# Second attention in groups of two units, its last norms gathered, loops written out

## What was changed

The loops of the mixture, the second attention and the last feed-forward are written out, so that waits have constant values, and the extra wait in `need` goes. In the second attention the units form groups (0, 1), (2, 3), (4, 5), (6, 7), (8). TensorE first does the pieces and the scores of the next group, piece, scores, piece, scores, and then the weighted sums of the whole group before it. The other engines take pieces and units in the same order. CL and EX get four places in place of three. The norms of the last 32 keys, before with each pair of heads, are computed once per batch behind the last piece of values. The repeated hunks that only replace `Fori` are cut.

```diff
@@ -206,11 +206,8 @@
 
         def batches(eng, body):
 
-            with eng.Fori(0, B // 2 - 1) as i:
-                body(i, 0, True)
-                body(i, 1, True)
-            body(B // 2 - 1, 0, True)
-            body(B // 2 - 1, 1, False)
+            for b in range(B):
+                body(b // 2, b % 2, b + 1 < B)
 
         def warm(function):
 
@@ -221,7 +218,6 @@
 
             for name, value in waits:
                 eng.wait_ge(sem(name), value)
-            eng.wait_ge(s_load, 16)
 
 
 
...
@@ -1323,7 +1319,7 @@
                 pe.wait_ge(sem("m_started"), 1)
                 for j in range(AHEAD):
                     hidden(XM[:, 0, :], j)
-                with pe.Fori(0, B) as i:
+                for i in range(0, B):
                     for q in range(PAIRS):
 
 
...
@@ -1348,7 +1344,7 @@
             @block.scalar
             def _(act):
                 warm(ACT.Gelu)
-                with act.Fori(0, B) as i:
+                for i in range(0, B):
                     for j in range(2 * E0):
 
                         need(act, ("m_h", at(i, 2 * E0, j + 1)), ("m_y", y_at(i, j // 4 + 1 - PAIRS)))
...
@@ -1382,6 +1378,7 @@
 
         S = ExitStack()
         NK = 288
+        RING = 4
         XK = ts("XK", [128, NK], F32R)
         QR = ts("QR", [128, 2, H, NP])
         KA = ts("KA", [128, 2, H, NK])
@@ -1389,8 +1386,8 @@
         K2 = ts("K2", [128, 2, 2 * H + 2])
         VM = ts("VM", [128, 2, 2, H * D])
         VR = ts("VR", [128, 2, 2, D])
-        CL = ts("CL", [128, 3, 2, NP])
-        EX = ts("EX", [128, 3, 2, NP])
+        CL = ts("CL", [128, RING, 2, NP])
+        EX = ts("EX", [128, RING, 2, NP])
         with nc.Block() as block:
             @block.tensor
             def _(pe):
@@ -1438,6 +1435,19 @@
         UN = H + 1
         PAIRS = H // 2
         VT0, VT1, VLAST = PAIRS, PAIRS + 1, PAIRS + 2
+        GROUPS = ((0, 1), (2, 3), (4, 5), (6, 7), (8,))
+        AHEAD = ((0, 1), (2, 3), (VT0, VT1), (VLAST,), ())
+
+        def slot(i, o, u):
+
+            return ((2 * i + o) * UN + u) % RING
+
+        def turns(i, o, k, ahead):
+
+            units = [(o, u) for u in GROUPS[k + 1]] if k + 1 < len(GROUPS) else [(o + 1, u) for u in GROUPS[0]] if ahead else []
+            pieces = AHEAD[k] if ahead else ()
+            n = max(len(units), len(pieces))
+            return [(pieces[m] if m < len(pieces) else None, units[m] if m < len(units) else None) for m in range(n)]
         with nc.Block() as block:
             @block.sync
             def _(sp):
...
@@ -1461,7 +1471,7 @@
                         q = QR[0:D, a, 2 * p:2 * p + 2, :]
                         nc.gpsimd.tensor_tensor(QR[D:128, a, 2 * p:2 * p + 2, :], q, q, ALU.mult).then_inc(sem("d_q2"), 1)
 
-                with pool.Fori(0, B // 2) as i:
+                for i in range(0, B // 2):
                     batch(i, 0)
                     batch(i, 1)
@@ -1482,10 +1492,14 @@
                         c = NP + t * H + 2 * p
                         nc.tensor.matmul(PS[:, bank, c:c + 2], SQ[:, p, t * 128:(t + 1) * 128], CO[:, C_NS:C_NS + 2],
                                          start=True, stop=True)
-                    for h in (2 * p, 2 * p + 1):
+
+                def last_norms(i, o):
+
+                    bank = 7 * (o % 2)
+                    for h in range(H):
                         r, c = h % 4, NP + 2 * H + h // 4
                         last = nc.tensor.matmul(PS[32 * r:32 * r + 32, bank, c:c + 1],
-                                                SQ[:, p, 256:288], CO[:, C_NS + h % 2:C_NS + h % 2 + 1],
+                                                SQ[:, h // 2, 256:288], CO[:, C_NS + h % 2:C_NS + h % 2 + 1],
                                                 start=True, stop=True)
                     last.then_inc(sem("d_norm"), 1)
 
@@ -1512,6 +1526,7 @@
                     elif s == VLAST:
                         need(pe, ("d_vm", atb("d_vm", i, o, 4, 2)))
                         split_product(PS[0:32, 5, :], Y_VO, H * D, XK[:, 256:288], True).then_inc(sem("d_v"), 1)
+                        last_norms(i, o)
 
                 def scores(i, o, u):
 
@@ -1532,22 +1547,26 @@
                                                         start=True, stop=True)
                         last.then_inc(sem("d_s"), 1)
 
+                def weigh(i, o, u):
+
+                    need(pe, ("d_e", atb("d_e", i, o, UN, u + 1)))
+                    if u == 0:
+                        need(pe, ("d_res", atb("d_res", i, o, 1, -1)), ("d_vm", atb("d_vm", i, o, 4, 4)))
+                    for t in range(2):
+                        last = nc.tensor.matmul(PS[t * D:(t + 1) * D, 7 * o, 0:NP],
+                                                VM[:, o, t, u * D:(u + 1) * D] if u < H else VR[:, o, t, :],
+                                                EX[:, slot(i, o, u), t, :], start=u == 0, stop=u == UN - 1)
+                    last.then_inc(sem("d_pv"), 1)
+
                 def body(i, o, ahead):
-                    for u in range(UN):
-                        if u + 2 < UN:
-                            scores(i, o, u + 2)
-                        elif ahead:
-                            scores(i, o + 1, u + 2 - UN)
-                        need(pe, ("d_e", atb("d_e", i, o, UN, u + 1)))
-                        if u == 0:
-                            need(pe, ("d_res", atb("d_res", i, o, 1, -1)), ("d_vm", atb("d_vm", i, o, 4, 4)))
-                        for t in range(2):
-                            last = nc.tensor.matmul(PS[t * D:(t + 1) * D, 7 * o, 0:NP],
-                                                    VM[:, o, t, u * D:(u + 1) * D] if u < H else VR[:, o, t, :],
-                                                    EX[:, u % 3, t, :], start=u == 0, stop=u == UN - 1)
-                        last.then_inc(sem("d_pv"), 1)
-                        if ahead:
-                            front(i, o + 1, u)
+                    for k, group in enumerate(GROUPS):
+                        for piece, unit in turns(i, o, k, ahead):
+                            if piece is not None:
+                                front(i, o + 1, piece)
+                            if unit is not None:
+                                scores(i, *unit)
+                        for u in group:
+                            weigh(i, o, u)
 
                 pe.wait_ge(sem("d_started"), 1)
                 for s in range(VLAST + 1):
@@ -1573,28 +1592,29 @@
                     last.then_inc(sem("d_qa"), 1)
 
                 def exps(i, o, u):
-                    need(act, ("d_cl", atb("d_cl", i, o, 2 * UN, 2 * u + 2)), ("d_pv", atb("d_pv", i, o, UN, u - 2)))
+                    n = slot(i, o, u)
+                    need(act, ("d_cl", atb("d_cl", i, o, 2 * UN, 2 * u + 2)), ("d_pv", atb("d_pv", i, o, UN, u - RING + 1)))
                     if u < H:
-                        nc.scalar.activation(EX[:, u % 3, :, :], CL[:, u % 3, :, :], ACT.Exp,
+                        nc.scalar.activation(EX[:, n, :, :], CL[:, n, :, :], ACT.Exp,
                                              scale=NG[:, u:u + 1]).then_inc(sem("d_e"), 1)
                     else:
-                        nc.scalar.activation(EX[:, u % 3, 0, :], CL[:, u % 3, 0, :], ACT.Exp, scale=NG[:, H:H + 1])
-                        nc.scalar.activation(EX[:, u % 3, 1, :], CL[:, u % 3, 1, :], ACT.Exp,
+                        nc.scalar.activation(EX[:, n, 0, :], CL[:, n, 0, :], ACT.Exp, scale=NG[:, H:H + 1])
+                        nc.scalar.activation(EX[:, n, 1, :], CL[:, n, 1, :], ACT.Exp,
                                              scale=NG[:, H + 1:H + 2]).then_inc(sem("d_e"), 1)
 
                 def body(i, o, ahead):
-                    for u in range(UN):
-                        if u + 1 < UN:
-                            exps(i, o, u + 1)
-                        elif ahead:
-                            exps(i, o + 1, 0)
-                        if ahead:
-                            front(i, o + 1, u)
+                    for k, group in enumerate(GROUPS):
+                        for piece, unit in turns(i, o, k, ahead):
+                            if piece is not None:
+                                front(i, o + 1, piece)
+                            if unit is not None:
+                                exps(i, *unit)
 
                 act.wait_ge(sem("d_started"), 1)
                 for s in range(PAIRS + 1):
                     front(0, 0, s)
-                exps(0, 0, 0)
+                for u in GROUPS[0]:
+                    exps(0, 0, u)
                 batches(act, body)
 
             @block.vector
@@ -1613,7 +1633,7 @@
                         v.tensor_copy(VM[:, a, s - VT0, :], PS[:, 5 + s - VT0, :]).then_inc(sem("d_vm"), 1)
                     elif s == VLAST:
                         need(dve, ("d_v", atb("d_v", i, o, 3, 3)))
-                        need(dve, ("d_norm", atb("d_norm", i, o, PAIRS, PAIRS)))
```

(30 more changed lines are left out.)

## What the kernel has to compute

```python
xn = _ln(x, ln_scale)
Q = jnp.einsum('bse,hef->bhsf', xn, W_q)
K = jnp.einsum('bse,hef->bhsf', xn, W_k)
V = jnp.einsum('bse,hef->bhsf', xn, W_v)
q2 = jnp.sum(Q * Q, axis=-1)[..., :, None]
k2 = jnp.sum(K * K, axis=-1)[..., None, :]
qk = jnp.einsum('bhsf,bhtf->bhst', Q, K)
sqdist = jnp.maximum(q2 + k2 - 2.0 * qk, 0.0)
scores = jnp.exp(-gamma * sqdist)
out = jnp.einsum('bhst,bhtf->bhsf', scores, V)
out = out.transpose(0, 2, 1, 3).reshape(B, S, H * E)
return out @ W_o.T
...
h = h + _L1_attn_ref(_layernorm(h, axis=-1), ...)
h = h + _L1_ffn_ref(_layernorm(h, axis=-1), ...)
```

## Where the time went without the edit

| what | value |
|---|---|
| median of three runs (range) | 856.31 us (841.6 to 857.07) |
| the profiled execution, and its span | 844.57 us, 842.8 us |
| TensorE, VectorE, ScalarE, GpSimd busy over the span | 86%, 58%, 42%, 32% |
| 600 to 640 us: TensorE, VectorE, ScalarE busy | 40.00, 28.35, 21.25 us |
| 640 to 680 us | 40.00, 28.52, 20.42 us |
| 680 to 720 us | 40.00, 28.58, 20.71 us |
| granted TensorE clock in these three stretches | 1.00 |
| 770 to 843 us (the end, mostly the last feed-forward): TensorE, VectorE, ScalarE busy | 56.50, 25.79, 25.75 us |
| one pass of the scores (128x270), nearly always, from its start to its end | 0.391 us |

### Profiler output for the unedited kernel

How to read it: one execution, slowest core, us unless ns; L and a number is a source line. 1 busy time by engine, 2 the same in 40 slices (tenths; PEclk the granted TensorE clock), 3 DMA queues, 4 the chain that set the end, 5 groups by cost and what they waited for, 6 DMA issues and landing times. The chain is left out here.

```text
span 842.8 us, 17331 instructions
## 1 busy us (share of the span) xinstructions
PE 720.7 (86%) x5920; PEld 554.7 (66%) x5920; DVE 484.6 (58%) x943; ACT 354.1 (42%) x834; POOL 268.1 (32%) x259
## 2 busy tenths in 40 slices
PE   3475779899999999999973999859999999983896
PEld 0154668788898988888763766537666666653675
DVE  2364754766858586685545334345777777745342
ACT  2033624354434435443222666434555555441342
POOL 6911532534444353444323122313222222103121
PEclk9999958999999999999975899976999999995798
DMA  8000000000000000000000000000000000000000
GB/s 298 0 1 0 2 1 1 2 2 1 2 2 2 1 2 2 2 2 1 2 1 0 1 0 0 0 0 2 2 1 0 0 0 0 1 1 1 4 11 12
DMA packets 4546, 7.60 MB, mean 9 GB/s; under 512 B 3529, under 2 KB 3529, under 8 KB 4233
## 3 DMA queue, kind: packets, MB, share of 16 engines
q10 hardware_dynamic: 576, 5.07, 1.5%
q1 hardware_dynamic: 3912, 1.76, 0.9%
HBM read 6.28 MB, written 0.55 MB: 8 GB/s over the span
## 5 line engine op out<-in xcount | busy, mean ns | idle before, releaser
L936 POOL TENSOR_TENSOR STD<-STD,NN 91x492 f32<-91x492 f32 (+1 forms) x96 | 103.9, 1099 | 175.2 <-DVE NN L1070 152.4
L1070 DVE SCALAR_TENSOR_TENSOR NN<-ST,PS 91x492 f32<-91x492 f32 x96 | 62.3, 661 | 64.7 <-PE PS L697 64.7
L697 PE MATMUL PS<-NN 128*91 128x123 f32 (+1 forms) x768 | 90.0, 268 | 8.3 <-DVE NN L1070 8.2
L697 PE MATMUL PS<-ST 128*91 128x123 f32 x768 | 92.8, 272 | 4.1 <-ACT ST L855 2.4
L697 PEld LDWEIGHTS PS<-NN 128*91 128x91 f32 x768 | 81.0, 159 | 17.9 <-DVE NN L1070 13.0
L697 PEld LDWEIGHTS PS<-ST 128*91 128x91 f32 x768 | 83.9, 159 | 9.8 <-ACT ST L855 4.1
L863 ACT ACTIVATE STD<-ST 91x492 f32<-91x492 f32 (+1 forms) x96 | 51.4, 562 | 70.2 <-DVE ST L1076 70.2
L1632 DVE TENSOR_SCALAR CL<-PS,K 128x270 f32<-128x270 f32 x144 | 65.9, 495 | 17.9 <-ACT EX L1578 7.0
L1526 PE MATMUL PS<-QR,KA 128*128 128x270 f32 x256 | 74.2, 415 | 0.0
L1076 DVE SCALAR_TENSOR_TENSOR ST<-PS,STD 91x492 f32<-91x492 f32 (+1 forms) x96 | 55.8, 599 | 15.5 <-POOL STD L936 7.9
L1578 ACT ACTIVATE EX<-CL,NG 128x540 f32<-128x540 f32 x64 | 47.3, 740 | 40.9 <-DVE CL L1632 40.9
(11 more groups left out here) (297 smaller groups left out, 1428.1 us busy)
## 6 DMA issues: line engine op xcount, KB each, us to landing
MB<-mat ACTq DMA_DIRECT2D x1, 2304.0 KB, 12.1
TP<-taps ACTq DMA_DIRECT2D x1, 1204.0 KB, 14.4
WI<-wide ACTq DMA_DIRECT2D x1, 890.0 KB, 5.1
MA<-mat ACTq DMA_DIRECT2D x1, 550.0 KB, 6.9
out<-OS SPq DMA_DIRECT2D x8, 45.0 KB
CO<-const SPq DMA_DIRECT2D x1, 324.0 KB, 3.6
XA<-xpatch SPq DMA_DIRECT2D x1, 256.0 KB, 2.8
CO<-const SPq DMA_DIRECT2D x1, 256.0 KB, 3.0
```

Source lines behind the costliest of these rows:

```text
L697: last = nc.tensor.matmul(PS[0:NL, PINV + q, h % 4 * SW + c0:(h % 4 + 1) * SW], x[:, h, 0:NL], x[:, h, c0:SW], start=True, stop=True)
L936: nc.gpsimd.tensor_tensor(TD[:, 4 * q:4 * q + 4, c0:SW], SA[:, 4 * q:4 * q + 4, c0:SW], NN[0:NL, 4 * q:4 * q + 4, c0:SW], ALU.subtract).th ...
L1070: v.scalar_tensor_tensor(out=NN[0:NL, own, :], in0=ST[0:NL, own, :], scalar=N_S, in1=heads4(PS[0:NL, PINV + q, 0:4 * SW]), op0=ALU.mult, o ...
```

## On the chip

Run time went up by 4.9%.

The changed kernel takes 890.2 us (median of ten runs, 886.22 to 909.68), the kernel before in runs beside it 848.67 us. The ratio is 1.0489, with a 95% interval of 1.0433 to 1.0546: 4.9% slower. The profiled execution took 890.07 us, with a span of 888.0 us.

A forecast was written before the change was run, and what follows sets the result against it. TensorE was taken to set the pace in the second attention and to bound the mixture stage. Terms: -13 (width changes) + 24 (chain) - 3 (loops) = +8 us, giving 864 us, range 844 to 882.

The forecast's parts named there:

- The chain: Second attention: TensorE's next key projection waits for copy, clamps, exponential, square; about 4.2 us per batch before 0.8 off, 24 us total.
- the discount: Second attention: 0.8 us per batch less waiting, for hops that get shorter without registers and the second wait.
- a late first copy: Second attention: the two additions into HT hold the first copy back by another 0.4 us.
- the clock: Second attention: the new gaps may also lower the granted clock; no size was given in the sum.
- The saving: Second attention: fewer tile-width changes, including those into the 32-column norms, save some 13 us over eight batches.
- fewer changes of tile width: Second attention: nine turns become five groups, eight width changes less, saving 1.4 us per batch.
- gathered norms: Second attention: three of four changes into the 32-column norms go, saving about 0.4 us per batch.
- written-out loops: Outside the second attention: they spare small waits, 3 us, mostly in the last feed-forward.

## Looking back

### Why the prediction was wrong

The prediction was 864 us: 8 us of loss on top of 856.31 us, the median of the three runs known then. The kernel before took 848.67 us in the ten runs beside the changed one, which took 890.2 us, a loss of 41.5 us.

**Main cause.** In the new order ScalarE's square of the keys just projected stands behind an exponential that takes clamps done after the copy of those keys, and TensorE's next key projection follows soon and needs the square. So it waits, through the square, for copy, clamps and exponential: 2.15 us and 1.55 us idle in each batch that projects the next one, and behind such waits the granted clock falls to half. With the square alone moved ahead of the exponential, and all else of the change kept, the kernel took 839.07 us in place of 890.2 us.

**The chain was foreseen, and its size before the discount was right.** The prediction named this chain and sized the waits at 2.0, 1.5 and 0.3 us, with 0.4 us more for a late first copy: 4.2 us per batch. Measured are waits of 2.15, 1.55 and 0.30 us, and 3.98 us per batch (24.35 us per batch with the waits filled by extra products, 20.37 us with the square moved). Two details of it were off. Its own terms, 3.3 us less 0.91 and 0.25, give 2.1 us and not 2.0 for the first wait. And it said that ScalarE "now" takes an exponential before the square, which it did before too; new is that this exponential depends on clamps behind the copy (before, it ran from 631.88 us during the copy of 631.45 us, and the square was ready 0.87 us before TensorE needed it).

**The step that failed: the clock.** The prediction said that "the new gaps may also lower the granted clock" and put no term for it into the sum. The trace shows 1.00 for most of a wait of 2.14 us and 0.50 for the full stretches behind it, with TensorE busy; from 600 to 720 us the kernel before had run at 1.00. When extra products filled the waits, so that TensorE had more to do but no long gap, the clock stayed at 1.00 and the time fell from 890.2 us to 874.05 us. In the profiled executions six batches take 169.3 us without the filling and 146.1 us with it. So this missing term is 16 us by the medians and 23 us in the traces, where the chain makes 24 us, and without its 16 us the time would have been inside the stated range of 844 to 882 us.

**The discount for shorter hops was wrong.** The prediction took 0.8 us per batch off the chain because waits with constants and without the extra one should cost less. Copy, clamps, exponential and square last 2.98 us by themselves (0.92, 0.91, 0.74, 0.41), and the whole way took 3.13 us: only 0.15 us are hops, 0.45 us in the three chains of a batch, so 0.8 us could not be saved. Nor did the hops shrink: copy to clamps is 0.03 us in the kernel before (copy from 629.23 for 0.92 us, clamps from 630.18) and 0.04 us in the changed one. The chain costs 3.98 x 7 = 28 us and not 24 us.

**The saving came in part.** Predicted were 13 us from fewer changes of tile width and gathered norms (the terms of the prediction, 1.4 and 0.4 us per batch, give 14 us for eight). With the square moved the kernel gained 8.9 us, all parts of the change together; a batch takes 20.37 us where it took 21.42. TensorE is still idle for 0.9 of every 40 us there, about 0.45 us per batch, in the small waits that are left. The Trainium skill, "TensorEngine Tiling (Array Packing)", section "Key Properties", says that a change of tiling mode drains TensorE; the trace agrees, as weighted sums and the scores or projections behind them start 0.35 to 0.41 us after the last weight load of the other width, now ten times per batch where they did it eighteen times. Eight changes less at 0.18 us each are 1.44 us, and 21.42 - 1.44 + 0.45 = 20.43 us is already the batch that was measured. By this estimate the gathered norms, priced at 0.4 us, gave next to nothing. In the kernel before the changes around them were short: the scores' weight loads began 0.16 us after the first of the norms' 32-column loads, with no idle time, where 0.41 us of it stand behind a weighted sum:

```profile
628.40 0.19 PEld L1472 LDWEIGHTS PS<-XK,WH 128*128 128x128 f32 x1 [0.41 <-issue]
...
631.68 0.14 PEld L1487 LDWEIGHTS PS<-CO,SQ 128*32 128x32 f32 x4
...
631.84 0.75 PEld L1526 LDWEIGHTS PS<-QR,KA 128*128 128x128 f32 x4
```

**The gain from written-out loops is not shown.** Predicted were 3 us, mostly in the last feed-forward. With the loops alone written out the ratio was 1.0005 (0.9961 to 1.0049), which just admits 3 us, but the profile had 96.0 us behind the last batch where the kernel before had 95.3 us.

The corrected sum: -8.9 us, +28 us for the waits and +16 us for the clock are +35 us; some 6 us of the measured 41.5 us are not accounted for. They lie in the kernel with filled waits, whose median of 874.05 us is 7 us above 839.07 + 28 us. In the profiled executions the sum closes better: over six batches -6.2 us (122.2 against 128.4), +23.9 us (146.1 against 122.2) and +23.2 us (169.3 against 146.1) are the 40.9 us that were lost there.

### What to carry to other kernels

When work is regrouped for one engine, write down the new order of every other engine too, with what each operation waits for, and look for a short operation that now stands behind a long wait. Here 0.41 us of squaring stood behind an exponential that it does not need; harmless as long as that exponential was ready early, this order turned a gain of 0.9% into a loss of 4.9% once the exponential came late. Where TensorE sets the pace at full clock, new waits of 2 us in a stream that was unbroken are to be priced twice, once for themselves and once for the half clock that may follow: here 28 us and 16 to 23 us. Put a term for the second into the sum. A cheap way to tell the two apart is to fill the wait with products of just its length, into columns that nobody reads; what the time then falls by is the clock's part.

### What the runs showed that was not expected

A kernel can get faster by more work on TensorE: 10 extra products per batch, in waits of 2.15 and 1.55 us, brought 890.2 us down to 874.05 us.

The clock fell unevenly. Of the six distances between marks three were 25.5 to 26.0 us, at a mean granted clock of 0.93, and three 30.2 to 30.9 us, at 0.72 to 0.77, with the same instructions. So the same gaps cost now 1 us and now 6 us over the 24.35 us at full clock. Not every wait of this length is followed by the low level: behind the one of 2.14 us that ended at 694.45 us the clock was 1.00 until 702 us, behind the one of 2.15 us that ended at 720.41 us it was 0.50 until 735 us at least. What decides this is open.

And an f32 product of 212 columns took 0.34 us (3.44 us for ten), twice what one pass of it takes: it stands in the records as two passes, and a filling has to count both.
